# Windowed attention: values times probabilities as K = 64 products on the array's two row halves, into two banks

## The edit

- `attend`: for each of the four key tiles two products with K = 64. Key slots 0 to 63 go against the tile's own 128 queries into bank 7; key slots 64 to 127 go against the own second half and the next tile's first half into bank 4. No columns are fed that need clearing.
- The turned probabilities are copied by one ACT instruction of 128x512 (before: 128x256 on ACT, then 128x512 on DVE with the multiplication by `sides`).
- The two banks must be added: ACT copies bank 4 to SBUF (`half_out`), DVE adds it to bank 7 into SBUF (`output_sum`), ACT makes the high part from the sum behind the exponentials, DVE the low part (`output_low`) at the end of the iteration, behind the inverse sums.
- The router's and the row lists' small products used bank 4; they now use bank 5, ahead of the scores, and `turn_probs` waits until DVE has read them.

```diff
             def turn_probs(h):
                 upto(pe, pn_done, h)
-                upto(pe, pt_rd[0], h - 1)
-                upto(pe, pt_rd[1], h - 1)
+                upto(pe, pt_rd, h - 1)
+                for t in tiles_at(FOLLOW_AT, h - 2):
+                    pe.wait_ge(lg5_rd, router_at(t))
+                if 0 <= h - CHUNK0 < NCHUNK:
+                    pe.wait_ge(lg5_rd, chunk_at(h - CHUNK0))
...
             def attend(h):
                 n, gg, hh = h // GH, h // GH % 2, h % GH
-                upto(pe, ot_rd, h - 1)
-                upto(pe, pt_rd[0], h)
-                upto(pe, pt_rd[1], h)
+                upto(pe, ot_sum, h - 1)
+                upto(pe, pt_rd, h)
+                low, high = slice(0, WIN), slice(WIN, P)
+                mine, behind = ps[7], ps[4].rearrange("p (a n) -> p a n", n=WIN)
+                turned = pT.rearrange("p (a n) -> p a n", n=WIN)
                 for k in range(TPB):
-                    n = min(KW, SEQ - k * P)
-                    last = pe.matmul(ps[7][:, k * P:k * P + n], vv[gg][:, k, hh * DH:(hh + 1) * DH], probs[:, k * KW + WIN:k * KW + WIN + n],
+                    v = slice(hh * DH, (hh + 1) * DH)
+                    pe.matmul(mine[:, k * P:(k + 1) * P], vv[gg][low, k, v], pT[low, k * P:(k + 1) * P],
+                              start=(k == 0), stop=(k == TPB - 1), skip_group_check=True)
+                    at = slice(2 * k + 1, 2 * k + 3) if k < TPB - 1 else slice(0, 2 * TPB, 2 * TPB - 1)
+                    last = pe.matmul(behind[:, at], vv[gg][high, k, v], turned[high, at],
                                      start=(k == 0), stop=(k == TPB - 1), skip_group_check=True)
                 last.then_inc(ot_ps, 1)
...
             for h in range(NH):
                 if h + 2 < NH:
                     project(h + 2)
+                small_products(h)
...
             def probs_out(h):
                 upto(act, pt_ps, h)
                 upto(act, ot_ps, h - 1)
-                nc.scalar.activation(pT[:, :, 2], ps[5][:, :].rearrange("p (t s n) -> p t s n", t=TPB, s=2)[:, :, 1], ACT.Copy).then_inc(pt_rd[0], 1)
+                nc.scalar.activation(pT, ps[5][:, :], ACT.Copy).then_inc(pt_rd, 1)
...
+            def half_out(h):
+                upto(act, ot_ps, h)
+                upto(act, ot_sum, h - 1)
+                nc.scalar.activation(half_sum, ps[4][:, :], ACT.Copy).then_inc(ot_parts, 1)
...
-                upto(act, ot_ps, h)
-                nc.scalar.activation(oT[gg][:, 0, hh], ps[7][:, :], ACT.Copy, scale=UP_X).then_inc(ot_hi, 1)
+                upto(act, ot_sum, h)
+                nc.scalar.activation(oT[gg][:, 0, hh], head_sum, ACT.Copy, scale=UP_X).then_inc(ot_parts, 1)
...
                 if h:
-                    output_high(h - 1)
+                    half_out(h - 1)
                 if h + 1 < NH:
                     exponentials(h + 1, (h + 1) % 2)
+                if h:
+                    output_high(h - 1)
                 probs_out(h)
...
-            def probs_out(h):
-                upto(dve, pt_rd[0], h)
-                upto(dve, ot_ps, h - 1)
-                a = ps[5][:, :].rearrange("p (t s n) -> p t s n", t=TPB, s=2)
-                nc.vector.tensor_tensor(pT[:, :, 0:2], a[:, :, 0].unsqueeze(2).to_broadcast([P, TPB, 2, WIN]),
-                                        sides[:, :].unsqueeze(1).unsqueeze(3).to_broadcast([P, TPB, 2, WIN]), ALU.mult).then_inc(pt_rd[1], 1)
...
+            def output_sum(h):
+
+                upto(dve, ot_rd, h - 1)
+                seen(dve, ot_parts, 2 * h)
+                nc.vector.tensor_tensor(head_sum, ps[7][:, :], half_sum, ALU.add).then_inc(ot_sum, 1)
 
             def output_low(h):
                 gg, hh = h // GH % 2, h % GH
-                seen(dve, ot_hi, h)
-                nc.vector.scalar_tensor_tensor(oT[gg][:, 1, hh], ps[7][:, :], UP_X, oT[gg][:, 0, hh], ALU.mult, ALU.subtract)\
+                seen(dve, ot_parts, 2 * h + 1)
+                nc.vector.scalar_tensor_tensor(oT[gg][:, 1, hh], head_sum, UP_X, oT[gg][:, 0, hh], ALU.mult, ALU.subtract)\
                     .then_inc(ot_rd, 1)
...
             for h in range(NH):
...
+                small_out(h)
                 if h + 1 < NH:
                     masked(h + 1)
                 for t in tiles_at(FOLLOW_AT, h - 1):
                     rows_low(t, 2)
+                if h:
+                    output_sum(h - 1)
...
-                if h:
-                    output_low(h - 1)
                 if ahead:
                     turned(h + 2, h % 2, 0)
                     turned(h + 2, h % 2, 1)
                 if h + 1 < NH:
                     inverse(h + 1)
-                probs_out(h)
+                if h:
+                    output_low(h - 1)
```

More of the change, by code:

```diff
@@ L44 @@
 XSLOTS = XT * P
-KW = P + WIN
 UP_X, UP_W = 16.0, 256.0
@@ L64, in constants @@
     c["pid"] = s[:, None]
-    c["sides"] = np.stack([s >= WIN, s < WIN], 1)
     c["order"] = K0 * (T - HT * (s[:, None] // E0) - np.arange(HT)[None, :])
@@ L122, in build @@
         pid = sb("pid", [P, 1])
-        sides = sb("sides", [P, 2])
         ident_bf = sb("ident_bf", [P, P], BF16)
@@ L309, in build @@
         pt_ps = loop_sem("pt_ps", "pe", 1, AHEAD)
-        pt_rd = [loop_sem("pt_rd0", "act", 1, AHEAD), loop_sem("pt_rd1", "dve", 1, AHEAD)]
+        pt_rd = loop_sem("pt_rd", "act", 1, AHEAD)
+        ot_sum = loop_sem("ot_sum", "dve", 1, AHEAD)
         ot_ps = loop_sem("ot_ps", "pe", 1, AHEAD)
         ot_rd = loop_sem("ot_rd", "dve", 1, AHEAD)
-        ot_hi, picked = sem("ot_hi"), sem("picked")
+        ot_parts, picked = sem("ot_parts"), sem("picked")
         op_ps = loop_sem("op_ps", "pe", 1, AHEAD)
@@ L427, in build @@
         ri = R6.take(P, TPB)
-        pT = R6.take(P, TPB, 3, WIN)
-        probs = pT.rearrange("p t s n -> p (t s n)")
+        pT = R6.take(P, SEQ)
+        head_sum = R6.take(P, SEQ)
+        half_sum = R6.take(P, SEQ)
         oT = [R6.take(P, 2, GH, SEQ, dt=F16) for _ in range(2)]
-        R6.at += 3 * TPB * (KW - P)
         R6_gap = R6.at
@@ L614, in added, with router_at, chunk_at @@
             return Z_ADDED + 16 * (ADDS * (t // TPB - 1) + k + 1)
+        def router_at(t):
+            return t - TPB + 2
+        def chunk_at(c):
+            return router_at(NT) + c
         def tiles_at(table, h):
@@ L710, in _ @@
             sp.dma_start(back, io["back"].rearrange("(c p) n -> p c n", p=P)).then_inc(w0_in, 16)
-            for t, name in ((ident[:, :], "ident"), (tri[:, :], "tri"), (iota[:, :], "iota"), (pid[:, :], "pid"), (sides[:, :], "sides"), (order, "order"), (norm_w[:, :], "norm_w")):
+            for t, name in ((ident[:, :], "ident"), (tri[:, :], "tri"), (iota[:, :], "iota"), (pid[:, :], "pid"), (order, "order"), (norm_w[:, :], "norm_w")):
                 sp.dma_start(t, io[name]).then_inc(consts_in, 16)
@@ L1105, in scores @@
                 upto(pe, sm_done, h - 1)
[L1106 to L1113, removed]
                 upto(pe, rope_done, 2 * h + 1)
@@ L1121, in scores, with small_products @@
                 last.then_inc(sc_ps, 1)
+            def small_products(h):
+                for t in tiles_at(FOLLOW_AT, h - 2):
+                    upto(pe, pt_rd, h - 1)
+                    router(t, ps[5][:, 0:E1 + 1]).then_inc(lg5_ps, 1)
+                if 0 <= h - CHUNK0 < NCHUNK:
+                    c = h - CHUNK0
+                    seen(pe, picked, c)
+                    upto(pe, pt_rd, h - 1)
+                    for i in range(CHUNK):
+                        last = pe.matmul(ps[5][:, 0:XW], ohlo1[:, c % 2, i], ohcol[:, c % 2, i], start=(i == 0), stop=(i == CHUNK - 1),
+                                         skip_group_check=True)
+                    last.then_inc(lg5_ps, 1)
             def turn_probs(h):
                 upto(pe, pn_done, h)
-                upto(pe, pt_rd[0], h - 1)
-                upto(pe, pt_rd[1], h - 1)
+                upto(pe, pt_rd, h - 1)
+                for t in tiles_at(FOLLOW_AT, h - 2):
+                    pe.wait_ge(lg5_rd, router_at(t))
+                if 0 <= h - CHUNK0 < NCHUNK:
+                    pe.wait_ge(lg5_rd, chunk_at(h - CHUNK0))
                 for k in range(TPB):
@@ L1561, in _ @@
                     act.drain().then_inc(exp_done, 1)
+            half_out(NH - 1)
             output_high(NH - 1)
@@ L1697, in _ @@
             nc.vector.scalar_tensor_tensor(nmr, nmr, -0.5, rstd, ALU.mult, ALU.mult)
-            dve.wait_ge(consts_in, 16 * 11)
+            dve.wait_ge(consts_in, 16 * 10)
             nc.vector.tensor_scalar(factors16[:, 0], factors, UP_W, None, ALU.mult)
@@ L1968, in masked @@
                 upto(dve, pe_done, h - 1)
[L1969 to L1974, removed]
                 for q in range(TPB):
@@ L1985, in inverse, with small_out @@
                 nc.vector.reciprocal(ri, rs).then_inc(rs_done, 1)
-            def probs_out(h):
-                upto(dve, pt_rd[0], h)
-                upto(dve, ot_ps, h - 1)
```

(25 more changed lines are left out.)

## What the kernel has to compute

```python
def _L1_attn_ref(x, ...):                    # 4 batches x 512 rows, H = 16, DH = 128, WIN = 64
    ...
    Q = _apply_rope(Q, cos, sin)
    K = _apply_rope(K, cos, sin)
    valid = (j <= i) & (j >= i - WIN + 1)
    mask = jnp.where(valid, 0.0, -jnp.inf).astype(x.dtype)
    scores = jnp.einsum('bhqd,bhkd->bhqk', Q, K) / math.sqrt(DH)
    attn = jax.nn.softmax(scores + mask[None, None], axis=-1)
    out = jnp.einsum('bhqk,bhkd->bhqd', attn, V)
    out = out.transpose(0, 2, 1, 3).reshape(b, l, H * DH)
    out = _lora_proj(out, wo, oA, oB, lora_scale)
    return residual + out
```

## Where the time went without the edit

| | before |
|---|---|
| median of 3 runs | 1129.76 us (1127.2 to 1130.77) |
| the profiled execution's own time | 1128.64 us |
| its span | 1126.8 us |
| granted TensorE clock, mean of the span | 0.958 |
| PE busy | 987.5 us (88%) |
| DVE busy | 854.3 us (76%) |
| ACT busy | 667.6 us (59%) |
| POOL busy | 541.6 us (48%) |
| chain of waits, by engine | PE 57%, DVE 15%, ACT 9% |

### One profiled run, no edit

One profiled execution on the slowest core, in us unless ns is written; L12 is line 12 of the kernel. 1 busy time (PEld: TensorE's weight loads), 2 busy tenths in 40 slices (PEclk: granted clock), 3 DMA queues, 4 the chain that ended last, 5 costly groups with the idle time before them and its releaser, 6 DMA issues.

```text
span 1126.8 us, 22276 instructions
## 1 busy us (share of the span) xinstructions
PE 987.5 (88%) x6773; PEld 652.7 (58%) x6773; DVE 854.3 (76%) x2247; ACT 667.6 (59%) x1738; POOL 541.6 (48%) x532
## 2 busy tenths in 40 slices
PE   3966888955899999999999999999987899999974
PEld 2645533433455666666676666767654578885442
DVE  4788458845698779768768899999846877775677
ACT  1732435514667865977867666666635877775332
POOL 0478556512664466543444444544421345553774
PEclk9988989976999999999999999999988999999997
DMA  9989699877564456131111001210039345553443
GB/s 338 338 231 348 156 253 317 291 276 209 85 148 105 109 108 151 34 80 38 62 53 39 22 18 38 90 39 1 1 125 318 101 129 146 145 139 97 132 128 97
DMA packets 97023, 155.99 MB, mean 138 GB/s; under 512 B 12272, under 2 KB 67312, under 8 KB 94096
## 3 DMA queue, kind: packets, MB, share of 16 engines
q1 hardware_dynamic: 77184, 115.42, 31.5%
q0 software_dynamic: 19728, 39.21, 15.8%
HBM read 104.84 MB, written 45.02 MB: 133 GB/s over the span
## 4 chain that ended last, share of the span: by engine, by line
PE 57%; DVE 15%; ACT 9%; issue 6%; DVEq 4%; DMA 3%; POOL 3%; POOLq 2%; ACTq 1%; SPq 0%
PE ps L1087 9%; PE ps L1256 6%; PE ps L1100 5%; PE ps L1150 5%; PE ps L1138 5%; PE ps L1118 3%; PE ps L1202 3%; PE ps L1219 3%; ACT arena L1508 2%; PE ps L1274 2%; PE ps L901 2%; DVE x_sb L1891 2%; PE ps L1128 1%; PE ps L984 1%; PE ps L1246 1%
## 5 line engine op out<-in xcount | busy, mean ns | idle before, releaser
L2332 POOL TENSOR_TENSOR arena<-arena 128x512 f32<-128x512 f32 x128 | 174.8, 1426 | 113.7 <-ACT arena L1485 113.7
L1087 PE MATMUL ps<-arena 128*128 128x512 f16 x768 | 178.9, 383 | 1.3 <-ACT arena L1485 1.3
L2337 POOL TENSOR_TENSOR arena<-arena 128x512 f32<-128x512 f32 x64 | 66.5, 1040 | 176.8 <-DVE arena L1985 176.8
L2374 POOL DMA_INDIRECT wvo<-xn_d,idx x79 | 75.7, 958 | 116.5 <-PE ps L1246 98.3
L1087 PEld LDWEIGHTS ps<-arena 128*128 128x128 f16 x768 | 75.5, 99 | 94.4 <-issue 4.0
L1508 ACT ACTIVATE arena<-arena 128x128 f32<-128x128 f32 x256 | 99.2, 390 | 41.1 <-DVEq L1980 41.0
L1484 ACT ACTIVATE arena<-ps 64x512 f32<-64x512 f32 x128 | 76.0, 593 | 53.0 <-DVE arena L1953 49.4
L1150 PE MATMUL ps<-wvo,arena 128*128 128x256 f16 x768 | 95.8, 277 | 5.7 <-DVE arena L1997 3.1
L1953 DVE TENSOR_TENSOR arena<-ps,wvo 128x512 f32<-128x512 f32 x128 | 84.7, 683 | 20.3 <-PE ps L1087 20.3
L1100 PE MATMUL ps<-wvo,arena 128*128 128x512 f16 x384 | 94.6, 383 | 5.8 <-ACT arena L1494 2.7
L1138 PE MATMUL ps<-arena 128*128 128x192 f32 (+1 forms) x512 | 93.9, 327 | 2.4 <-DVE arena L1991 2.4
(11 more groups left out here) (295 smaller groups left out, 2196.6 us busy)
## 6 DMA issues: line engine op xcount, KB each, us to landing
arena<-wqk_d SPq DMA_DIRECT2D x16, 1024.0 KB, 5.6
arena<-in_wgu SPq DMA_DIRECT2D x32, 384.0 KB, 7.8
y_d<-wvo SPq DMA_DIRECT2D x79, 128.0 KB, 2.4
z_d<-wvo SPq DMA_DIRECT2D x8, 1024.0 KB, 4.2
z_d<-wvo SPq DMA_DIRECT2D x2, 4096.0 KB, 27.2
arena<-in_wdn SPq DMA_DIRECT2D x32, 192.0 KB, 10.4
arena<-z_d SPq DMA_DIRECT2D x12, 512.0 KB, 4.3
arena<-z_d POOLq DMA_DIRECT2D x12, 512.0 KB, 6.8
```

The costliest lines, as they stand in the source:

```text
L1087: last = pe.matmul(ps[s][:, :], wqk[gg][:, s * DC + c, w, hh * DH:(hh + 1) * DH], hx[bb][:, :, x, c * P:(c + 1) * P], start=(c == 0 and w ...
L2332: nc.gpsimd.tensor_tensor(qk_s[:, s], qk_s[:, s], sin, ALU.mult).then_inc(sin_done, 1)
```

## Measured

Run time went up by 1.6%.

The changed kernel takes 1148.1 us (median of 7 runs, 1145.13 to 1149.21), the kernel before, on the same chip, 1130.1 us (8 runs, 1127.2 to 1130.87). The ratio is 1.0157, with a 95% interval of 1.014 to 1.0174: slower by 1.6%, some 18 us. The two profiled executions differ by as much: spans of 1144.8 and 1126.8 us.

What follows compares the result with a forecast made beforehand. PE was taken to bound the stage, with DVE also near its limit in the last heads. Savings of 5 to 9 and 4 to 8 us against 15 us of waits plus 1 gave about 3 us more: 1133 us, range 1116 to 1152.

Steps and rivals of the forecast that it cites:

- PE saves 0.15 to 0.28 us a head, because row halves overlap: Product of values and probabilities on PE: 16 instructions of 128 columns on half the rows replace 8, saving at best 0.28 us.
- Only some 32 heads keep the saving, and in the last 30 PE waits for small products, 20 times 0.4 us: Heads where PE alone bounds save 5 to 9 us; in the last 30, PE waits for DVE's read before turning probabilities.
- The low part ends 1.9 us later and costs PE 7 waits of 1 us at the first quarter of a group: Low part on DVE, behind rotations and inverse, ends at 654.61 instead of 652.71; one head in four waits up to 2.5 us.
- VectorE's work stays, ScalarE's copy is free: On DVE the 0.66 us multiplication goes and a sum of that size comes; ACT gains a copy and has room.
- The last head's chain costs 1 us: At the last head, a longer chain through two more 0.6 us passes adds 1 us.
- If the weight loads of the halves don't overlap, 1150 us: Case for the row-half product on PE: without overlapping weight loads the kernel takes 1150 us; no separate chance given.
- The waits were forecast at 15 us: PE's waits in the stage: 7 of 1 us and 20 of 0.4 us, 15 us together, partly paid by PE's saving.
- 9 to 17 us of saving on the array: PE's product saving: 5 to 9 us over some 32 heads, plus 4 to 8 us in the last 30.

## Afterwards

### Why it came out slower

The main cause: the two banks have to be added before the high part can be made. That pushes the high part behind the exponentials and the low part behind the rotations and the inverse sums, so that VectorE and ScalarE deliver later in iterations where they are already behind. PE waits 15.6 us longer between the stage's first and last projection (37.3 against 21.7 us), 8.6 us of it for the low part at the first output quarter of a group of heads. Behind four of the waits TensorE's clock fell to its lower level, which made PE's work there 5.9 us longer. Against that stand 8.0 us by which PE's work in the other iterations got shorter. In steps, each a measured ratio to the kernel before:

| kernel | ratio | step, at 1129 us |
|---|---|---|
| row halves, bank 4 never read | 0.9978 | |
| with the sum's work on both engines, waited for by nobody | 1.0011 | +3.7 us |
| with high and low part at their late places | 1.0102 | +10.3 us |
| with the real sum, written to PSUM | 1.0150 | +5.4 us |
| as changed, the sum in SBUF | 1.0157 | +0.8 us, not measurable |

Each step is the difference of two ratios times 1129. Only the second is clear by a wide margin of its intervals (0.9991 to 1.0031 against 1.0081 to 1.0122); the intervals of the first step overlap, and those of the third just part.

Point by point, what was forecast:

- *PE saves 0.15 to 0.28 us a head, because row halves overlap.* Right, at the lower end: 1.30 us became 1.09 us for the product, 0.06 us went to the group behind it, and iterations without side work fell from 8.05 to 7.90 us. Outside the four iterations with a lower clock PE's busy time fell by 8.0 us.
- *Only some 32 heads keep the saving, and in the last 30 PE waits for small products, 20 times 0.4 us.* Wrong for the changed kernel: each of the iterations 46 to 60 kept 0.11 to 0.16 us, and no such wait is among its rows. The wait exists: the same kernel without the sum lost 12.2 us in 14 such waits. Whether it appears hangs on when VectorE comes to its chunk, which the rows of the kernel before can't tell for the kernel after.
- *The low part ends 1.9 us later and costs PE 7 waits of 1 us at the first quarter of a group.* The right mechanism and nearly the right total: inside the loop 4 waits with 10.2 us, against 2 with 1.6 us before, so 8.6 us more. (A fifth, of 2.9 us, is the last head's, against 1.4 us before.) The single waits were larger, and only in part where they were expected: two stand in the last 30 heads, where VectorE is behind on the average, but the two longest, 4.76 and 2.10 us, stand in iterations 17 and 5 of 64, where VectorE was behind for a moment with masked scores and side work. The reason was too narrow as well, since it counted only the low part's own move on VectorE. In the kernel before, that move alone changed nothing (1128.61 us, ratio 1.0008), while with the high part behind the exponentials as well and the added work on both engines the two moves took the kernel from 1129.35 to 1141.26 us.
- *VectorE's work stays, ScalarE's copy is free.* By their sums, yes: 861.7 against 854.3 us busy on VectorE. Put in without anything that waits for it, this work took the kernel without the sum from 1124.96 to 1129.35 us. PE's wait for ScalarE's copy of the values, now behind the high part and a wider copy, went from 1.4 to 5.4 us, and its wait for the output's accumulation from 2.6 to 5.6 us. The forecast had neither.
- *The last head's chain costs 1 us.* 1.5 us: from the end of the last product to the last output projection 2.84 us (844.49 to 847.33), against 1.37 us before (829.02 to 830.39). All behind iteration 60 grew by 3.1 us.
- *If the weight loads of the halves don't overlap, 1150 us.* The measured time lies near that, but not on that way: the loads do overlap, with starts within 0.01 us of each other.

The sum of the forecast was 3 us slower, with a range up to 1152 us; measured were 18 us slower. The waits were forecast at 15 us and came to 15.6 us in the loop, and that is in part luck: 8 of the 15 us, the small products, did not come, and waits that the forecast didn't have took their place. The step that failed is what it left out or put too high around them: it priced a wait at its own length, where the clock behind the waits cost another 5.9 us; it counted on 9 to 17 us of saving on the array, where 8.0 us came; and it had 1 us for all that lies outside the loop, where 1.4 us came ahead of it, for which no cause is shown, and 3.1 us behind.

Putting the low part back early does not mend it: with the high part ahead of the exponentials ScalarE waited 79.1 us for sums, and the kernel took 1163.13 us. What stays open is the split between the high part's place and the low part's under full load, which was not run, and the last 0.8 us.

### What to carry to other kernels

When a product is split over row halves, price what joins the halves, not the product: here 0.21 us were saved on the array, and an addition that stands between PE's result and ScalarE's copy moved two more instructions behind other work. Where a tuned loop has one consumer at a group's border, look at the iteration with the worst side work in front of that border, since a mean over the stage hides it: here four of 63 iterations grew by 13.6 us together, and all the others cancelled out. Look at the granted clock behind each wait that a change adds, since a wait can cost more than its length. And test a reordering together with the load that comes with it: the low part's move was free in the kernel before, and together with the high part's, in a kernel with the sum's work, it cost 10 us.

### What the runs showed of the hardware

- Weight loads of the two row halves run side by side, too: twin fp32 loads of 64x128 start within 0.01 us and last 0.19 us each, and a pair of matmuls of 128 columns starts every 0.11 us.
- The low part, a VectorE instruction of 128x512 with both inputs in SBUF, takes 0.65 to 0.69 us, or 1.08 to 1.46 us where GpSimd's normalisation started first, and GpSimd's 1.04 us become 1.40 us where VectorE did. With one input in PSUM it is 0.69 us at the most and GpSimd's 1.04 us in every head. Taking these collisions away (21 us of VectorE's busy time) moved the kernel by nothing that could be measured: by iteration 45 it was 6.9 us ahead, then PE waited 5.5 us for small products that it had not waited for.
- Where VectorE's work falls against GpSimd's decides whether four small VectorE instructions in a row take 0.93 or 2.91 us. That makes small changes hard to read from sums.
- The clock can fall behind one wait of TensorE inside a busy stage: 12 matmuls of 256 columns took 2.54 us right behind a wait of 4.76 us, and 1.48 us behind one of 1.14 us in the same iteration of the kernel before.
